# A graph-attention layer on one core: the prefetch of the adjacency shifted by three bodies, a shorter stretch for the coefficients, and the ring loaded between the last stores

## The chip, the cores and the metric

The kernel runs on one core of one Trainium2 chip. The metric is the device time of one execution in microseconds (us); lower is better. TensorE (PE) multiplies, VectorE (DVE), ScalarE (ACT) and GpSimd (POOL) work elementwise, and SyncE (SP) issues most of the DMAs. Every time below comes from one profiled execution of the kernel before the change or from its timed runs.

## The reference

One layer of graph attention with a layer norm ahead of it, on 8192 nodes with 256 features and 4 heads of 64:

```python
h = jnp.maximum(_layernorm(x, axis=-1), 0.0)
hp = (h @ W).reshape(n, HEADS, OUT_DIM)
e_src = einsum('nhd,hd->nh', hp, a_src);  e_dst = einsum('nhd,hd->nh', hp, a_dst)
scores = leaky_relu(e_src[:, None, :] + e_dst[None, :, :], 0.2)
scores = where((adj > 0)[:, :, None], scores, -inf)
alpha = softmax(scores, axis=1)
out = x + einsum('ijh,jhd->ihd', alpha, hp).reshape(n, 256)
```

`adj` is a dense 8192 x 8192 matrix of int32 (268 MB), nearly all zeros. The exponential of a leaky ReLU of a sum is one of two products of a factor of i and a factor of j, depending on the sign of the sum. So the kernel never builds the scores: it multiplies two 0/1 masks (sum positive, sum negative, each ANDed with the adjacency) by weights that depend on j alone, and scales the rows of the result.

## The kernel before, in words

**Sizes.** The output rows i are cut into 8 blocks of 1024 (`NI`), the summed index j into 32 pairs of 128 (`NT`), and 8 such pairs make a body (`BT`), so that a head has 4 bodies (`NB`) and the main loop has 8 blocks x 4 heads x 4 bodies = 128 bodies of 8 steps. `n` counts bodies, `g` counts heads of blocks (0 to 31).

**Stage 1, projection** (L432 to L446, L618 to L632, L886 to L912). 32 steps t, two rows of 128 nodes each: ACT normalises (L419), PE transposes (L883), DVE copies (L615), PE projects (L896), ACT stores `hsb` and the two scores `sd` (L425, L443). From t = 9 on each step also takes one tile of the adjacency of block 0: SP loads it as int32 (`load_tile`, two DMAs of 512 KB, L237), DVE turns it into bytes in two halves (`convert`, L593), PE transposes it (L876), ACT stores it in `adjT` (L430). `raw` and `nat` have two slots each, so SP's next load waits for a conversion. 23 of the 32 tiles of block 0 are made this way, the 24th right after.

**Stage 2, coefficients** (L633 to L700, L447 to L459). From the scores come the maximum over nodes (with one operation of GpSimd, L343), exponentials on ACT, and on DVE a long line of small dependent operations: `coef` (rows' factors), `gg` (the weights' factors), `bias`, `meta` (the thresholds that travel with the weights) and `den` (the weights' last columns in two f16 parts).

**Stage 3, packing** (L258 to L269, L350 to L361, L460 to L476, L705 to L741, L921 to L936). 32 packs in 8 rounds of 4 (`NPB` buffers). For each, DVE scales rows of `hsb` (`scaled_rows`, L711, two outputs of 128x512 in one instruction), ACT rounds them to f16 (L465, twice), PE forms what was lost (L926, L931), ACT and DVE write these low parts (L470, L722), GpSimd copies the meta columns (L354) and two columns of `den` (L357), and SP stores the pack of 550 KB to DRAM (L265). A buffer is used again when its store has landed (`pk_st`). Two of the buffers are the ring `wslot` itself, one lies in `raw`, one in `minus`. In each round one more tile of block 0 is loaded, converted (L601), transposed and stored (L475): tiles 24 to 31.

**Between.** After the last store SP waits for the first two, loads the four slots of the ring from `pack` (L274), and loads one more tile (L276). PE fills the accumulators with ones (L940). ACT begins with the first comparisons.

**Stage 4, main loop** (L278 to L315, L478 to L503, L743 to L808, L946 to L980). Each step: ACT (and for 3 of 8 steps partly DVE, L752) compares the scores against thresholds (L491), DVE ANDs with `adjT` (`plus_mask`, L769) and derives the other mask (`minus_mask`, L777), PE multiplies (L966, 32 matmuls of 130 columns). In the first body of each head ACT copies the accumulators of the head before (`sums_out`, L515), and DVE and GpSimd finish it. The first body of all does that too, for a head that does not exist (that is what the ones are for). In the first 7 blocks each body also prefetches two tiles of the next block: SP transposes the converted tile by DMA (L296) and loads a further one (L237), DVE converts (L608). In the last block nothing is prefetched. `turned` counts the transposes that have landed.

Order is set by semaphores alone; each engine works through its own list.

## Time and profile before

| | |
|---|---|
| runs | 2111.43, 2112.34, 2115.20 us (median 2112.34) |
| the profiled execution | 2111.34 us, of which the profile's span is 2109.8 us |
| busy: PE, ACT, DVE, POOL | 2017.0 (96%), 1950.3 (92%), 1867.9 (89%), 192.1 us (9%) |
| DMA | 536 MB, 254 GB/s on average |
| stages 1, 2, 3, between, 4, the end | to 126.7, 142.9, 225.0, 237.0, 2097.9, 2109.8 us |

The 1.5 us between span and time lie outside what the profile records. The shares of busy time are averages over stages with different limits: PE is never idle in the main loop and often idle ahead of it.

### The profile page before, as it was taken

To read this page: it belongs to the slowest core of one execution; us is meant where nothing else is said; L and a number is where in the kernel's file an instruction comes from. 1 tells how busy PE (TensorE), PEld (TensorE's weight loads), DVE (VectorE), ACT (ScalarE), POOL (GpSimd) and SP (SyncE) were. 2 spreads that over 40 slices of the span, in tenths; PEclk is the share of its full clock that TensorE was granted. 3 is DMA by queue.
4 is the path that set the end of the run, shared out by engine and by line. 5 is a ranking of instruction groups with operands and counts; after the bars stand their busy time and mean duration, and the time that the engine had idled before them with its cause. 6 is when DMAs were issued, how large, how long until landed. Compare 5 with 4: busy or idle time off the path is not lost.

```text
span 2109.8 us, 92662 instructions
## 1 busy us (share of the span) xinstructions
PE 2017.0 (96%) x33624; PEld 1969.3 (93%) x33624; DVE 1867.9 (89%) x3194; ACT 1950.3 (92%) x2166; POOL 192.1 (9%) x272
## 2 busy tenths in 40 slices
PE   6866799999999999999999999999999999999998
PEld 4644699999999999999999999999999999999997
DVE  6778789999999999999999999999999999987875
ACT  4767999999999999999999999999999999999996
POOL 0024200000001000000010000100000100000000
PEclk9988899999999999999999999999999999999999
DMA  6869999999999999999999999999999999963332
GB/s 232 285 215 334 285 267 269 273 282 278 277 281 276 274 280 272 271 277 268 284 276 274 285 275 276 275 276 267 280 268 285 275 274 282 277 178 95 100 90 75
DMA packets 607771, 536.11 MB, mean 254 GB/s; under 512 B 256256, under 2 KB 520960, under 8 KB 607744
## 3 DMA queue, kind: packets, MB, share of 16 engines
q1 hardware_dynamic: 601600, 519.03, 86.2%
q0 software_dynamic: 6144, 16.79, 2.6%
q8 instruction: 10, 0.16, 0.0%
q14 instruction: 17, 0.14, 0.0%
HBM read 450.44 MB, written 26.54 MB: 226 GB/s over the span
## 4 chain that ended last, share of the span: by engine, by line
PE 90%; DMA 4%; DVE 2%; issue 1%; ACT 1%; SPq 0%; POOL 0%; DVEq 0%; ACTq 0%; POOLq 0%
PE acc L966 88%; DMA pack<-raw 2%; DMA raw<-in_adj_dram 2%; PE acc L896 1%; DVE nat L593 0%; PE acc L926 0%; PE acc L883 0%; DVE plus L615 0%; SPq L237 0%; DVE minus L551 0%; PE acc L931 0%; ACT raw L465 0%; ACT plus L491 0%; ACT adjT L430 0%; ACT accs L515 0%
## 5 line engine op out<-in xcount | busy, mean ns | idle before, releaser
L491 ACT ACTIVATE plus<-srep,hbias 128x1024 int8<-128x1024 f32 x1664 | 1738.2, 1157 | 5.7 <-PE acc L966 1.4
L966 PE MATMUL acc<-wslot,plus 128*128 128x130 f16 x16384 | 1096.7, 220 | 10.8 <-ACT accs L515 10.8
L966 PE MATMUL acc<-wslot,minus 128*128 128x130 f16 x16384 | 1096.5, 220 | 0.0
L966 PEld LDWEIGHTS acc<-wslot,plus 128*128 128x128 fp8e5 x16384 | 970.8, 98 | 13.9 <-issue 11.0
L966 PEld LDWEIGHTS acc<-wslot,minus 128*128 128x128 fp8e5 x16384 | 971.4, 98 | 0.0
L769 DVE SCALAR_TENSOR_TENSOR plus<-plus,wslot,adjT 128x512 uint32<-128x512 uint32 x1024 | 723.9, 745 | 92.8 <-DMA wslot<-pack 59.9
L777 DVE TENSOR_SCALAR minus<-plus 128x512 uint32<-128x512 uint32 x1024 | 400.3, 426 | 42.8 <-PE acc L966 42.6
L752 DVE TENSOR_SCALAR plus<-srep,wslot 128x1024 uint8<-128x1024 f32 x384 | 291.7, 760 | 34.4 <-DMA wslot<-pack 33.9
L608 DVE TENSOR_SCALAR nat<-raw 128x2048 uint8<-128x2048 int32 x224 | 274.8, 1227 | 0.0
L379 POOL COPY hbias<-bias 128x64 f32 x30 | 12.7, 422 | 1481.9 <-DVE osb L838 1481.9
L515 ACT ACTIVATE accs<-acc 128x390 f32<-128x390 f32 (+1 forms) x198 | 73.1, 477 | 62.7 <-PE acc L966 62.7
L376 POOL DMA_DIRECT2D out_dram<-osb x64 | 68.6, 1076 | 116.6 <-DVE osb L838 101.8
L896 PE MATMUL acc<-minus,plus 128*128 128x264 f32 x256 | 72.1, 405 | 6.5 <-DVE plus L615 5.9
L372 POOL DMA_DIRECT2D osb<-in_x_dram x64 | 61.2, 960 | 142.9 <-DMA out_dram<-osb 115.0
L896 PEld LDWEIGHTS acc<-minus,plus 128*128 128x128 f32 x256 | 44.2, 193 | 17.1 <-DVE plus L615 7.2
L593 DVE TENSOR_SCALAR nat<-raw 128x1024 uint8<-128x1024 int32 x48 | 32.9, 688 | 23.3 <-DMA raw<-in_adj_dram 23.3
L425 ACT ACTIVATE adjT<-acc 128x256 f32<-128x256 f32 x64 | 24.7, 386 | 31.1 <-PE acc L896 31.1
L816 DVE TENSOR_TENSOR accs<-accs 128x1040 f32<-128x1040 f32 x33 | 40.8, 1235 | 7.7 <-ACT accs L515 7.7
L926 PE MATMUL acc<-plus,ident 128*128 128x256 f32 x128 | 41.5, 455 | 0.6 <-issue 0.5
L821 DVE TENSOR_TENSOR accs<-accs,coef 128x1040 f32<-128x1040 f32 x33 | 40.8, 1235 | 0.0
L711 DVE TENSOR_TENSOR plus<-adjT,accs 128x1024 f32 (+1 forms) x32 | 38.9, 1220 | 1.6 <-DVE minus L722 1.1
L419 ACT ACTIVATE plus<-adjT,minus 128x256 f32<-128x256 f32 x64 | 38.6, 605 | 1.7 <-DVE minus L575 1.4
(110 smaller groups left out, 470.1 us busy)
## 6 DMA issues: line engine op xcount, KB each, us to landing
raw<-in_adj_dram SPq DMA_DIRECT2D x516, 512.0 KB, 4.7
wslot<-pack SPq DMA_DIRECT2D x516, 275.0 KB, 4.4
srep<-srow SPq DMA_DIRECT2D x33, 512.0 KB, 4.7
pack<-wslot SPq DMA_DIRECT2D x16, 550.0 KB, 6.6
adjT<-in_x_dram SPq DMA_DIRECT2D x4, 2048.0 KB, 17.8
osb<-in_x_dram POOLq DMA_DIRECT2D x64, 128.0 KB, 5.2
out_dram<-osb POOLq DMA_DIRECT2D x64, 128.0 KB, 4.3
pack<-raw SPq DMA_DIRECT2D x8, 550.0 KB, 7.5
```

What stands on the lines that cost most here:

```text
L372: pool.dma_start(osb[:, buf, b::2, :], rows_of(x_t, g, b)).then_inc(x_in, 16)
L376: pool.dma_start(rows_of(out_t, g, b), osb[:, buf, b::2, :]).then_inc(o_st, 16)
L491: ins = act.activation(cm[:, :, b].bitcast(mybir.dt.int8), srep[:, odd, :], ACT.Identity, bias=hbias[:, odd, r + b:r + b + 1], scale=HUGE)
L515: act.activation(accs[:, first_row:first_row + m, :], acc[:, k, 0:m * GP].rearrange("p (a g) -> p a g", a=m)[:, :, 0:GW], ACT.Copy).then_i ...
L608: dve.tensor_scalar(nat[:, s, :, :], raw[:, s, :, :], 0.0, float(0xF8), ALU.is_gt, ALU.mult).then_inc(nat_rdy, 1)
L752: dve.tensor_scalar(plus[:, tt % NC, :].rearrange("p (f b) -> p f b", b=2)[:, :, 1], srep[:, odd, :], wslot[:, s, XB:PKB].bitcast(f32)[:, ...
L769: dve.scalar_tensor_tensor(out=masked, in0=masked, scalar=wslot[:, s, XB:PKB].bitcast(u32)[:, j:j + 1], in1=adjT[:, ib % 2, tb * BT + tt, ...
L777: dve.tensor_scalar(minus[:, tt % NM, :].bitcast(u32), plus[:, tt % NC, :].bitcast(u32), 1, TWOS, ALU.logical_shift_right, ALU.bitwise_and ...
L816: dve.tensor_tensor(accs[:, :, 0:G1], accs[:, :, 0:G1], accs[:, :, G1:GW], ALU.add).then_inc(added, 1)
L896: ins = pe.matmul(acc[:, 2 + 2 * u + b, 0:WE], hnT[:, b, k * P:(k + 1) * P], wext[:, k, :], start=(k == 0), stop=(k == KC - 1))
L926: pe.matmul(lows(s)[:, k, :], ident[:, :], x32[:, s, 1, CT * k:CT * (k + 1), :].rearrange("p r g -> p (r g)"), start=True, stop=False, ski ...
L966: ins = pe.matmul(group(m, i), rows, wts[:, 2 * k + b, m, 0:GW], start=first and tt == 0 and b == 0 and i == rows_in(bank)[0], stop=False, ...
```

## The change

- The prefetch: 26 tiles of block 0 (`EARLY`) are made in the projection, at every t from 3 on but 9, 17 and 25 (`TILE_AT`). No tile is made in the packing. The last 6 come through the main loop's prefetch, whose bodies now work three bodies further behind (`BEHIND`): bodies 0 to 2 prefetch for block 0 itself, and bodies 112 to 114, in the last block, make the last tiles. The DVE's waits at the head of a block go; one at body 115 comes. Two tiles loaded over again at the end (a wrapped index) are no longer loaded.
- The coefficients: the square root and `cg` are computed during the projection; ACT touches Exp once (`warm`) ahead of its wait; the reciprocal of powers of two becomes an XOR of exponent bits; `gg` is formed head by head as the exponentials come. `den`, `meta`, `bias` and the last scaling of `coef` move from DVE to GpSimd, the last two behind the packing. DVE starts `scaled_rows` ahead of the masks of `meta`.
- The ring: packs 2 and 3 change places. In the last round SP waits for store 0 and loads ring slots 0 and 1 ahead of store 2, and waits for store 1 and loads slots 2 and 3 ahead of store 3. DVE waits for store 2 and no longer for store 3.
- The missing head: PE's ones go, and ACT's first body takes no sums; GpSimd sets `accs` to one instead. PE's first body waits for no sums. ACT's loop runs over pairs of heads.
- PE's projection is written out over all 32 t.

```diff
-    EARLY = 24
-    LAG = 10
+    TILE_AT = [t for t in range(3, NT) if t % 8 != 1]
+    EARLY = len(TILE_AT)
+    BEHIND = (NT - EARLY) // 2
...
+            def store_pack(c4, s):
+                hold(sp, hi_rdy, c4 * (2 * NPB) + (2 * s + 10))
+                hold(sp, lo_rdy, c4 * NPB + (s + 5))
+                hold(sp, lom_rdy, c4 * NPB + (s + 3))
+                hold(sp, meta_cp, c4 * (3 * NPB) + (3 * s + 3))
...
-                    if s == 1:
-                        hold(sp, nat_rdy, c4 + (EARLY + 3))
-                        load_tile(c4 + (EARLY + 1), 0)
...
+            for s in range(NPB):
+                store_pack(H * NCH // NPB - 1, s)
+                if s > 0 and s < 3:
+                    sp.wait_ge(pk_st[s - 1], 16 * (H * NCH // NPB + 1))
+                    for k in range(2 * s - 2, 2 * s):
+                        sp.dma_start(wslot[:, k, :], pack[0, k, :, :]).then_inc(w_slot[k], 16)
+            sp.wait_ge(pk_st[3], 16 * (H * NCH // NPB + 1))
+            load_tile(EARLY + 1, 1)
...
-                            hold(sp, nat_rdy, n * 2 + (NT + s + 3))
+                            hold(sp, nat_rdy, n * 2 + (EARLY + s + 3))
...
             pool.wait_ge(g_rdy, 1)
+            pool.tensor_copy(den1[0], gg1).then_inc(pseq, 1)
+            pool.tensor_scalar(hs[:, :, 0:2 * SLOTT], dd, -1.0, None, ALU.mult).then_inc(pseq, 1)
+            pool.tensor_copy(hs[:, :, 2 * SLOTT:METAW]..., pat...).then_inc(pseq, 1)
+            pool.wait_ge(pseq, 5)
+            pool.tensor_tensor(den1[1], gg1, den1[0], ALU.subtract).then_inc(pseq, 1)
+            pool.wait_ge(pseq, 6)
...
+            pool.tensor_scalar(bias..., dd, HUGE, None, ALU.mult).then_inc(bias_rdy, 1)
+            pool.wait_ge(bias_rdy, 1)
+            for buf in range(2):
+                pool.tensor_copy(hbias[:, buf, :], bias[:, buf, :]).then_inc(hb_rdy[buf], 1)
+
             pool.wait_ge(meta_cp, 3 * H * NCH)
-            pool.wait_ge(coef_rdy, 2)
+            pool.wait_ge(hb_rdy[1], 1)
+            pool.wait_ge(x32_rdy, H * NCH)
+            pool.memset(accs[:, :, :], 1.0).then_inc(out_rdy, 6)
+            cf = coef[:, 1:, :, 0]
+            pool.wait_ge(coef_rdy, 1)
+            pool.tensor_scalar(cf, cf, 2.0 ** -12, None, ALU.mult).then_inc(coef_rdy, 1)
...
+                if t - 1 in TILE_AT:
+                    store_T(TILE_AT.index(t - 1))
+            store_T(EARLY - 1)
+
+            act.activation(warm, rstd[:, 0:1], ACT.Exp, scale=0.0)
...
-                        if first and tt == 4:
-                            sums_out(g)
+                    if sums and tt == 4:
+                        sums_out(g)
...
-            link(dve.reciprocal(pw, pw))
+            link(dve.tensor_scalar(pw.bitcast(u32), pw.bitcast(u32), 0x7F800000, None, ALU.bitwise_xor))
...
+            dve.wait_ge(sT_st, 16)
+            scaled_rows(0, 0)
+            scaled_rows(0, 1)
...
-                        if tt == BT - 1:
-                            dve.wait_ge(turned[1], ib * (NT // 2 * 16) + 32)
...
+                    if not prep and isinstance(tb, int) and tb == BEHIND:
+                        for s in range(2):
+                            dve.wait_ge(turned[s], n * 16 + 16)
...
-                    hold(dve, turned[0], ib * (NT // 2 * 16) + 16)
-                    hold(dve, turned[1], ib * (NT // 2 * 16) + 16)
...
-            dve.wait_ge(pk_st[3], 16 * (H * NCH // NPB + 1))
+            dve.wait_ge(coef_rdy, 2)
+
+            dve.wait_ge(pk_st[2], 16 * (H * NCH // NPB + 1))
...
-            for bank in range(6):
-                for r in rows_in(bank):
-                    ins = pe.matmul(group(bank // 3, r), identb[:, :], oneb[:, :], start=(r % 3 == 0), stop=False,
-                                    skip_group_check=True)
-                if bank < 5:
-                    ins.then_inc(bank_done, 1)
-            ins.then_inc(zero_done, 1)
```

## Rows read from the trace of the kernel before

**Rows 1.** The chain that ended last, in order of time: start us, us, what.

```profile
236.97 1860.86 PE acc L966 x32742
```

**Rows 2.** Stretches: length, busy us (x instructions) by engine, PE clock, DMA share, GB/s.

```profile
34.00:45.00 11.00, 11.00 (x58) 8.01 (x57) 7.50 (x27) 8.43 (x25) 0.00 (x0) 1.00 0.01 4
45.00:126.70 81.70, 70.79 (x452) 52.77 (x450) 57.69 (x145) 58.77 (x138) 0.00 (x0) 1.00 0.85 276
142.90:225.00 82.10, 55.78 (x264) 37.02 (x264) 67.62 (x73) 60.61 (x105) 46.95 (x99) 0.84 0.96 301
400.00:1900.00 1500.00, 1500.00 (x26423) 1497.47 (x26421) 1392.01 (x2319) 1453.78 (x1498) 116.74 (x130) 1.00 0.97 272
1900.00:2098.00 198.00, 198.00 (x3495) 197.83 (x3493) 150.84 (x271) 181.47 (x187) 9.52 (x12) 1.00 0.33 93
```

**Rows 3.** DVE in the projection, in order of time: start us, us, engine, line.

```profile
22.66 0.42 DVE L615 COPY plus<-acc 128x256 f32<-128x256 f32 x1 [1.15 <-issue]
...
45.10 0.42 DVE L615 COPY plus<-acc 128x256 f32<-128x256 f32 x1 [0.47 <-PE acc L883]
...
53.11 0.69 DVE L593 TENSOR_SCALAR nat<-raw 128x1024 uint8<-128x1024 int32 x1 [1.90 <-DMA raw<-in_adj_dram]
...
125.59 0.69 DVE L593 TENSOR_SCALAR nat<-raw 128x1024 uint8<-128x1024 int32 x1 [1.67 <-DMA raw<-in_adj_dram]
```

**Rows 4.** ACT and DVE in the coefficients' stretch, in order of time.

```profile
133.24 0.33 ACT L454 ACTIVATE accs<-accs,small 128x64 f32<-128x64 f32 x1
...
134.49 1.75 DVE L661 RECIPROCAL accs<-accs 128x256 f32<-128x256 f32 x1
...
138.16 0.29 DVE L674 TENSOR_SCALAR accs<-accs 128x256 uint32<-128x256 uint32 x1
...
141.97 1.29 DVE L593 TENSOR_SCALAR nat<-raw 128x1024 uint8<-128x1024 int32 x2
143.18 3.49 DVE L711 TENSOR_TENSOR plus<-adjT,accs 128x1024 f32<-128x1024 f32 x3
```

**Rows 5.** POOL, in order of time.

```profile
1.42 1.94 POOL L331 MEMSET wslot<- 128x2200 uint32 x1
...
143.96 0.49 POOL L354 COPY wslot<-minus 128x12 uint32 x1 [3.41 <-DVE nat L593]
144.40 2.39 POOL L357 COPY wslot<-accs 128x16 f16 x2
...
150.54 1.19 POOL L354 COPY minus<-minus 128x12 uint32 x1
```

**Rows 6.** Instructions of L357, L711, L722: duration ns min/median/max, first and last start.

```profile
L357 POOL COPY wslot<-accs x32: 248/256/1297, 144.4 to 216.2; 128x16 f16 x32
...
L711 DVE TENSOR_TENSOR plus<-adjT,accs x32: 1206/1220/1226, 143.2 to 216.7; 128x1024 f32 x28, 128x1024 f32<-128x1024 f32 x4
...
L722 DVE TENSOR_TENSOR wslot<-plus,wslot x16: 681/690/715, 146.6 to 217.8; 128x512 f16<-128x512 f32 x16
```

**Rows 7.** SP's queue: first issue us, us to the last, of so many DMAs.

```profile
148.17 2.36 SPq L265 DMA_DIRECT2D pack<-wslot  x2
...
156.77 1.69 SPq L265 DMA_DIRECT2D pack<-wslot  x2
...
217.44 1.98 SPq L265 DMA_DIRECT2D pack<-wslot  x2
```

**Rows 8.** Issue to landing of all 32 pack stores (L265).

```profile
DMA to landing us min/median/max: 3.2/6.9/8.9
```

**Rows 9.** The start of the main loop, in order of time.

```profile
226.11 2.47 SPq L274 DMA_DIRECT2D wslot<-pack  x4
...
234.02 1.41 DVE L769 SCALAR_TENSOR_TENSOR plus<-plus,wslot,adjT 128x512 uint32<-128x512 uint32 x2 [10.11 <-ACT plus L491]
...
236.35 2.16 ACT L515 ACTIVATE accs<-acc 128x390 f32<-128x390 f32 x6
236.97 1.89 PE L966 MATMUL acc<-wslot,plus 128*128 128x130 f16 x16 [10.84 <-ACT accs L515]
```

More of the change, by code:

```diff
@@ new lines, in at_head, with at_body @@
+            def at_head(g, odd):
+                hold(act, s_ld[odd], (g // 2) * 16 + 16)
+                hold(act, hb_rdy[odd], g // 2 + 1)
+            def at_body(odd, g, tb, sums=False):
+                n = g * NB + tb
+                for tt in range(BT):
+                    r = 2 * (tb * BT + tt)
+                    hold(act, steps, n * BT + (tt + 1))
+                    cm = plus[:, tt % NC, :].rearrange("p (f b) -> p f b", b=2)
+                    for b in range(2):
+                        if b == 0 or tt not in DVE_CMP:
+                            ins = act.activation(cm[:, :, b].bitcast(mybir.dt.int8), srep[:, odd, :],
+                                                 ACT.Identity, bias=hbias[:, odd, r + b:r + b + 1],
+                                                 scale=HUGE)
+                    ins.then_inc(cmp_act, 1)
+                    if sums and tt == 4:
+                        sums_out(g)
@@ L505, in sums_out, with to_next @@
+            def to_next(g, odd):
+                for tb in range(1, NB):
+                    at_body(odd, g, tb)
+                at_head(g + 1, 1 - odd)
+                at_body(1 - odd, g + 1, 0, True)
             def sums_out(g):
@@ L517, in sums_out @@
                                    ACT.Copy).then_inc(out_rdy, 1)
-            act.wait_ge(zero_done, 1)
             act.wait_ge(lo_rdy, H * NCH + NPB)
-            act.wait_ge(meta_cp, 3 * H * NCH)
-            blocks(act, body)
+            at_head(0, 0)
+            at_body(0, 0, 0)
+            with act.Fori(0, NI * H // 2 - 1) as gp:
+                for odd in range(2):
+                    to_next(gp * 2 + odd, odd)
+            to_next(NI * H - 2, 0)
+            for tb in range(1, NB):
+                at_body(1, NI * H - 1, tb)
             sums_out(NI * H)
@@ L958, in body @@
                             hold(pe, masks_rdy, n * BT + (tt + 1))
-                        if first and tt == 0:
+                        if first and tt == 0 and taken:
                             hold(pe, out_rdy, g * 6 + (bank + 1))
```

256 lines of the change are left out of this document (99 added, 157 removed).

## The prediction

> **What bounds the kernel now.** I read the chain of waits in order of time first. From 236.97 us it is one piece, PE's L966 for 1860.86 us [rows 1]: the main loop is PE's, without a gap. The busy time by stretch says how firmly: from 400 to 1900 us PE is busy all of the time, ACT 97%, DVE 93% at a DMA share of 0.97. In the last block, where no tile is prefetched, DVE falls to 76% and DMA to 0.33, and PE is still busy throughout [rows 2]. So prefetching more or less does not move the loop, as long as DVE keeps its 7%. What can move is the 237 us ahead of the loop.
>
> There, three things. In the projection DVE waits for tiles: the conversions that waited start at 53.11 and, 20 tiles later, at 125.59 [rows 3], 3.62 us a tile, while a step without a tile takes (45.10 - 22.66) / 9 = 2.49 us [rows 3], and from 34 to 45 us the DMA engines lie idle with two tiles already loaded [rows 2]. In the coefficients' stretch one engine at a time works; it ends when DVE starts L711 at 143.18 [rows 4]. In the packing DMA is at a share of 0.96 [rows 2]: a store lands after 6.9 us in the median, 3.2 us at best [rows 8], and a round takes (217.44 - 156.77) / 6 = 10.1 us [rows 7]. DVE's two instructions a pack, 1.22 and 0.69 us [rows 6], would need 7.7 us a round.
>
> **The change part by part.** The times are those of the profiled execution, counted to PE's first product.
>
> *Projection.* 26 tiles instead of 23, from t = 3. That step starts at 22.66 + 3 x 2.49 = 30.1; both first tiles have landed by 34, the first, I take it, by 31. Then 25 intervals of 3.62 us reach 121.5. The three steps without a tile cost 2.49 us each if nothing hides them and nothing if the loads fill the gap; I take 1 us each: 124.5, against 125.59: **-1.1**. Ends: 3.4 us a tile with the gaps hidden -9 (I use -5, since the conversions' own chain stays), nothing hidden and a start at 33 gives +5.
>
> *Coefficients, on DVE.* The reciprocal (1.75 us) becomes an operation like L674 (0.29). Of the 6.9 us from its end at 136.24 to 143.18 [rows 4] only the last two factors of `gg` and one product stay on the way, about 0.9 us by L674; eight `gg` operations lie under the exponentials, ten others move behind the first two `scaled_rows` or to GpSimd, the conversion goes. 1.5 + 6.9 - 0.9 = 7.5: **`scaled_rows` starts 7.5 us earlier**, with the term above at 134.6. The early Exp gains nothing: two `store_T` still stand before the table load, as now.
>
> *Coefficients, on GpSimd.* This takes most of it back. The first store needs `meta` and `den`. GpSimd may begin after DVE's first two `scaled_rows` (2.4 us) and five small operations (1.5): at 138.5. Four operations follow. None is in the trace on POOL. From below, DVE's price for such sizes: 0.3 to 0.7 us each, 1.7 together; from above, four times the 1.94 us of a memset over 2200 columns [rows 5], 7.8. I take 2.4, since at that memset's rate 512 columns take 0.45 and 256 half of it, with the two-operand one dearer. But GpSimd shares with a busy DVE: its copy of 128x16 takes 0.25 us in the median and up to 1.30 [rows 6], and the first three copies of the packing took 2.83 us (143.96 to 146.79) while DVE ran L711 [rows 5]. So each of the four also waits up to one L711, say 0.8 us: 138.5 + 2.4 + 3.2 = 144.1, the three copies 2.8: first store at **147.0**, against 148.17. DVE alone would have allowed 139.6, five us behind its first `scaled_rows` as now (143.18 [rows 4] to 148.17 [rows 7]). Behind this wait stand the copies of all later packs on POOL, on SP every store, and with them ACT's second round.
>
> *Packing.* Each round loses one tile: its two loads of 512 KB beside four stores of 550 KB, one conversion, eight transposes and one copy of ACT. A store now lands nearer 3.2 to 4 us than 6.9. The second round's first store comes 3.2 us (landing) and 2.9 us (ACT, PE, ACT) after the first: 153.1, against 156.77. Then DVE's 7.7 us bounds the round from below. GpSimd's three copies a pack took 2.2 us per pack in the dense stretch (143.96 to 150.54 for three [rows 5]), 8.8 a round. I take 8.2. Six rounds: last round's first store at **202.3** against 217.44. Ends: 7.7 a round, and today's 10.1 if DMA was not what set it.
>
> *Between.* Today DVE's L769 starts 16.6 us after the last round's first store (217.44 to 234.02 [rows 7, 9]), since store 3 and the ring (issued at 226.11 [rows 9]) run together behind a tile load. After: store 0 lands some 4 us after issue, two ring slots go out, store 2 follows at about 5.5 us instead of 4 and lands within 5.5: DVE may start at **11.0**. That SP wait holds stores 2 and 3 back by 1.5 us; it would cost that much were store 2 not still ahead of today's store 3. Hidden in these 11 us: GpSimd's `bias`, two `hbias` (by 7), its memset of `accs` (1.94 us by L331 [rows 5]) and the scaling of `coef`, and ACT's comparisons from 7 on. If GpSimd falls 3 us behind, they set the start.
>
> *The missing head.* PE waits today until 236.97, 2.95 us after DVE's start, because ACT's six copies begin at 236.35 [rows 9]. After, it follows DVE by one L769, 0.75 us. Some is paid again: DVE then has less lead over PE while it still does the six steps of the epilogue in that body. I put 1.0 us back.
>
> PE starts at 202.3 + 11.0 + 0.75 = 214.0 instead of 236.97: -22.9, with 1.0 back **-21.9**.
>
> *Main loop.* 115 bodies prefetch instead of 112: 6 more conversions, 6 DMA transposes and 12 loads of 512 KB there, four wrapped loads fewer. They take DVE some 7 us, hidden under PE, as seven blocks of the same work are today [rows 2]. Were the cover gone they would cost 7. Tile 27 is loaded after store 3 lands, about 16 us after the last round's first store, and wanted at about 22. The wait at body 115 comes once; a transpose there is issued after PE's fourth step of body 114, 7 us before PE needs the mask: nothing, at most 2. The removed waits at block heads were no gap of PE: no gain.
>
> Sum: 2111.34 - 21.9 = 2089.4, of which 1.5 us lie outside the span; this execution was 1 us under the median. I say **2090**.
>
> **The rivals.**
>
> *GpSimd out of the way* (faster still). If its four operations take the lower bound and slip between DVE's, the second round's first store comes at 149 and rounds take 7.7: 195.2, PE at 206 to 207: 2081 to 2083. For it: POOL is busy 47 of 82 us now; against: the 1.30 us copies [rows 6].
>
> *The round stays long.* If the round of 10.1 us is the chain of waits and PE's low clock (0.84 on average in the packing [rows 2]) more than DMA, six rounds take 60.6: 213.7, PE at 225.4, -10.6 after the give-back: 2101. Against it: landings of 6.9 where 3.2 is possible [rows 8].
>
> *DVE is held by GpSimd.* Should each of the 12 copies of a round stop DVE for its 0.25 us, a round takes 7.7 + 3.0 = 10.7 us: 217.3, PE at 229: 2105. Against it: DVE's own durations do not stretch, 1206 to 1226 ns [rows 6]. The Trainium skill, in SBUF — State Buffer, section "SBUF: two separate sides", calls the port pair of VectorE and GpSimd an exclusive lock: a DVE operation with two SBUF inputs and a GpSimd operation that reads SBUF exclude each other, whoever came first keeping the pair for its whole instruction. By that rule this rival would be the sum. The trace bears out half of it, GpSimd's waiting.
>
> *GpSimd paces the packing* (slower). If every one of its three copies waits out a DVE operation, (1.22 + 0.69) / 2 and 0.25 of its own, a pack takes 3.6 us and a round 14.4: 239.5, PE at 251: 2127. It decides from 12 us a round on, 3 us a pack (236.97 - 11.75 - 153.1 over six). For it: the first pack took 2.8 us. Against: the stall it makes idles DVE and so frees GpSimd.
>
> *The loop pays.* If the three shifted bodies starve PE at the start, the 7 us above and some waits for tiles 26 to 31 return: 2099.
>
> **How the numbers follow.** Chances: the forecast 0.50 (2084 to 2096 by the ends of its terms taken together in part); GpSimd out of the way 0.14; the round stays long, or the loop pays, 0.22; DVE held 0.04; GpSimd pacing near 12 us a round, where nothing is won, 0.05; above that, slower, 0.05. The range of 2080 to 2106 takes in all but the fast end of the second case and the last two, some 0.15. A change of 0.2%, 4.2 us, is about what a measurement of this kernel can tell from none. Faster by more: 0.50 + 0.14 + 0.22 + 0.04 = 0.90; same 0.05; slower 0.05.
>
> **What would show it.** PE's first L966 at about 214; the first pack store near 147 with POOL as its releaser; `scaled_rows` at about 135; rounds of 8.2 us with landings under 5 us and a DMA share below 0.9 in the packing; DVE's first mask of the loop 11 us after the last round's first store; the main loop 1860 us long, PE without a gap. Wrong would be a loop longer by over 3 us, or rounds of 10 us with short landings (then the chain of engines, not DMA, set them).

## The result and the profile after

The changed kernel takes 2103.98 us, median of 6 runs (2103.19 to 2105.75), beside 2113.17 for the kernel before (2111.43 to 2115.20): a ratio of 0.9957, 95% interval 0.9944 to 0.9970. It is faster, by 9.2 us where 22 were forecast. The profiled execution took 2103.27 us (before 2111.34), its span is 2101.7. The time lies inside the range given, but 13.9 us off the sum. The text below goes after these 13.9 us.

The chain that ended last in the changed kernel: start us, us, what.

```profile
125.59 5.48 DMA raw<-in_adj_dram
...
145.65 6.68 issue
152.33 2.25 POOL minus L366
...
183.18 1.15 POOL minus L382
184.60 3.31 DMA pack<-minus
...
210.45 5.31 DMA pack<-wslot
216.93 4.88 DMA pack<-minus
223.95 75.29 PE acc L961 x1280
299.32 1790.47 PE acc L961 x31462
```

Against [rows 1] TensorE starts its loop at 223.95 instead of 236.97, 13.0 us earlier. And the loop is longer: two pieces, with 0.08 us lost between them, that end at 2089.79, 1865.84 us after the start instead of 1860.86. The 6.68 us of "issue" at 145.65 is the line on which most of the study hangs: the chain runs through a wait for which the profile shows no releaser. In the packing, from 168 to 208 us, the chain holds GpSimd's copies (L379, L382), the time between them, and a single landing of a store, the 3.31 us shown.

Stretches of the changed kernel, in the columns of [rows 2].

```profile
34.00:45.00 11.00, 9.09 (x60) 7.00 (x60) 8.16 (x24) 7.25 (x20) 0.00 (x0) 1.00 0.74 241
45.00:126.00 81.00, 68.92 (x446) 52.95 (x445) 58.62 (x153) 58.91 (x140) 0.00 (x0) 1.00 0.82 267
158.00:212.00 54.00, 39.43 (x156) 24.16 (x156) 45.49 (x51) 43.91 (x80) 47.67 (x88) 0.85 0.76 293
400.00:1900.00 1500.00, 1500.00 (x26357) 1493.74 (x26354) 1391.30 (x2316) 1451.81 (x1496) 122.79 (x130) 1.00 0.98 275
```

The DMA engines now work from 34 us on, as meant (share 0.74 where it was 0.01). In the packing their share fell from 0.96 to 0.76.

VectorE of the changed kernel in the projection and the coefficients' stretch; L630 is now the conversion, L684 `scaled_rows`.

```profile
32.46 0.69 DVE L630 TENSOR_SCALAR nat<-raw 128x1024 uint8<-128x1024 int32 x1 [0.44 <-DMA raw<-in_adj_dram]
...
131.10 0.69 DVE L630 TENSOR_SCALAR nat<-raw 128x1024 uint8<-128x1024 int32 x1 [1.99 <-DMA raw<-in_adj_dram]
...
141.12 2.36 DVE L684 TENSOR_TENSOR plus<-adjT,accs 128x1024 f32<-128x1024 f32 x2
```

The last conversion that waits starts at 131.10, 5.5 us later than in [rows 3]. From it to `scaled_rows` it is 10.0 us, 17.6 before [rows 3, 4].

GpSimd of the changed kernel behind VectorE's last coefficient operation.

```profile
144.97 0.61 POOL L365 CAST accs<-accs 128x512 f16<-128x512 f32 x1 [10.15 <-DVE accs L729]
152.33 2.25 POOL L366 TENSOR_SCALAR minus<-accs 128x256 f32<-128x256 f32 x1 [6.75 <-issue]
...
155.03 1.15 POOL L371 TENSOR_TENSOR accs<-accs 128x512 f16<-128x512 f32 x1
156.81 0.20 POOL L379 COPY wslot<-minus 128x12 uint32 x1 [0.63 <-POOL accs L371]
```

The cast for `den` starts at once; the product for `meta` behind it stands idle for 6.75 us. SP's queue then reads so:

```profile
157.90 1.61 SPq L277 DMA_DIRECT2D pack<-wslot  x2
...
163.58 2.37 SPq L277 DMA_DIRECT2D pack<-wslot  x2
...
210.45 1.59 SPq L277 DMA_DIRECT2D pack<-wslot  x2
215.78 0.83 SPq L289 DMA_DIRECT2D wslot<-pack  x2
216.93 0.40 SPq L277 DMA_DIRECT2D pack<-minus  x1
```

The first pack store leaves 9.7 us later than in [rows 7], the last round's first one 7.0 us earlier: a round takes (210.45 - 163.58) / 6 = 7.8 us instead of 10.1. From its issue to its landing a store takes 3.2 us in the median (3.5 for those from `raw`), where [rows 8] has 6.9.

The loop's start, to be held against [rows 9]:

```profile
222.94 1.42 DVE L777 SCALAR_TENSOR_TENSOR plus<-plus,wslot,adjT 128x512 uint32<-128x512 uint32 x2 [7.74 <-issue]
```

TensorE follows at 223.95, 1.0 us behind; before it was 2.95.

### The profile page after: what moved, and what is told of

Read it like the earlier page. It is cut to its first block, busy times and chain, and to the rows that moved or that the text cites. A ratio compares the mean times of both kernels' runs of the same rounds, so it can differ in the third digit from the quotient of the medians.

```text
span 2101.7 us, 91660 instructions
## 1 busy us (share of the span) xinstructions
PE 2016.1 (96%) x33560; PEld 1965.1 (94%) x33560; DVE 1861.5 (89%) x3190; ACT 1943.2 (92%) x2155; POOL 211.2 (10%) x278
## 4 chain that ended last, share of the span: by engine, by line
PE 90%; DMA 3%; issue 2%; DVE 1%; SPq 1%; POOL 1%; ACT 1%; POOLq 0%; DVEq 0%; ACTq 0%
PE acc L961 89%; DMA raw<-in_adj_dram 2%; PE acc L906 1%; SPq L244 1%; SPq L250 0%; DMA pack<-minus 0%; DVE nat L630 0%; ACT adjT L466 0%; DVE minus L588 0%; POOL minus L382 0%; POOL wslot L382 0%; DMA pack<-wslot 0%; DVE plus L645 0%; POOL wslot L379 0%; DMA pack<-raw 0%
## 5 line engine op out<-in xcount | busy, mean ns | idle before, releaser
L523 ACT ACTIVATE plus<-srep,hbias 128x1024 int8<-128x1024 f32 x1664 | 1738.4, 1156 | 10.1 <-PE acc L961 8.8
L961 PEld LDWEIGHTS acc<-wslot,plus 128*128 128x128 fp8e5 x16384 | 971.2, 98 | 17.0 <-issue 10.1
L638 DVE TENSOR_SCALAR nat<-raw 128x2048 uint8<-128x2048 int32 x230 | 281.6, 1225 | 0.0
L630 DVE TENSOR_SCALAR nat<-raw 128x1024 uint8<-128x1024 int32 x52 | 35.7, 686 | 19.9 <-DMA raw<-in_adj_dram 19.9
L893 PE MATMUL acc<-ident,plus 128*128 128x128 f32 x128 | 26.6, 292 | 16.2 <-DVE small L621 9.2
L930 PEld LDWEIGHTS acc<-plus,ident 128*128 128x128 f32 x128 | 26.2, 227 | 15.7 <-DVE plus L684 10.0
```

The costliest lines, as they stand in the source:

```text
L523: ins = act.activation(cm[:, :, b].bitcast(mybir.dt.int8), srep[:, odd, :], ACT.Identity, bias=hbias[:, odd, r + b:r + b + 1], scale=HUGE)
L638: dve.tensor_scalar(nat[:, s, :, :], raw[:, s, :, :], 0.0, float(0xF8), ALU.is_gt, ALU.mult).then_inc(nat_rdy, 1)
L930: pe.matmul(lows(s)[:, k, :], ident[:, :], x32[:, s, 1, CT * k:CT * (k + 1), :].rearrange("p r g -> p (r g)"), start=True, stop=False, ski ...
L961: ins = pe.matmul(group(m, i), rows, wts[:, 2 * k + b, m, 0:GW], start=first and tt == 0 and b == 0 and i == rows_in(bank)[0], stop=False, ...
```

## The experiments

Line numbers differ by a few from kernel to kernel. "The loop" is the time from TensorE's first product to the start of ScalarE's last sums: 1860.95 us before, 1865.93 after. Single stages are read from one execution each. The kernel before stood beside each set: 2113.89 us (E1 to E4), 2114.57 (E5 to E8), 2113.77 (E9 to E12), 2113.87 (E13 to E15).

**E1: is GpSimd's first tensor_scalar slow?** A tiny one on scratch, 4 us into the kernel:

```diff
+            pool.memset(small[:, 30:31], 1.0).then_inc(warm_rdy, 1)
+            pool.wait_ge(warm_rdy, 1)
+            pool.tensor_scalar(small[:, 31:32], small[:, 30:31], -1.0, None, ALU.mult).then_inc(warm_rdy, 1)
             pool.wait_ge(dmax_rdy, 1)
             pool.partition_all_reduce(dmax, cmax, P, bass.bass_isa.ReduceOp.max).then_inc(D_rdy, 1)
```

> The changed kernel with one GpSimd tensor_scalar on a single column run early, ahead of the wait for the maximum. In the changed kernel the first tensor_scalar of GpSimd (128x256) begins 6.75 us after the operation before it and ends 9 us after it; the first store is at 157.9 us. Theory A, the first use of an operation of GpSimd is dear: the wait goes, the first store moves to 151 or earlier, PE's first product from 224 to 217 to 220, the time falls by 4 to 7 us. Theory B, GpSimd is shut out while DVE's two-operand instructions follow each other without a gap: nothing moves, first store at 157 to 158, time the same within 1 us.

2104.47 us, ratio 0.9956 [0.9939, 0.9973]. GpSimd's rows:

```profile
4.77 0.23 POOL L361 TENSOR_SCALAR small<-small 128x1 f32<-128x1 f32 x1
...
153.31 1.78 POOL L370 TENSOR_SCALAR minus<-accs 128x256 f32<-128x256 f32 x1 [7.23 <-issue]
```

The wait is still there. I read this as support for the rival, that VectorE, which runs two-operand instructions back to back from 145.68 to 153.85 in the changed kernel, shuts GpSimd out. That reading was wrong, as E8 and E9 show: between the two rows stands the all-reduce over partitions.

**E2: are the steps without a tile dear?**

```diff
-    TILE_AT = [t for t in range(3, NT) if t % 8 != 1]
+    TILE_AT = list(range(6, NT))
```

> The changed kernel with the 26 tiles at t = 6 to 31 without a gap, instead of t = 3 to 31 without 9, 17, 25. Theory, steps without a tile stand on the path in full because both slots are full and DMA waits: the last conversion starts at 127 to 128.5 us instead of 131.1, all that follows 3 us earlier, time lower by about 3 us. Rival, the rate of loading alone sets the end: the last conversion stays at 130.5 or later, or goes up by the later start, time the same.

2106.78 us, ratio 0.9970 [0.9957, 0.9982]. The first conversion starts at 37.77, the last at 134.23 instead of 131.10. The gaps are not what makes the projection long: without them the tiles come 3.86 us apart, and from the first conversion to the last it is 96.5 us instead of 98.6, which the later start more than takes back.

**E3: does the ring between the last stores hold them up?**

```diff
                 store_pack(H * NCH // NPB - 1, s)
-                if s > 0 and s < 3:
-                    sp.wait_ge(pk_st[s - 1], 16 * (H * NCH // NPB + 1))
-                    for k in range(2 * s - 2, 2 * s):
-                        sp.dma_start(wslot[:, k, :], pack[0, k, :, :]).then_inc(w_slot[k], 16)
+            for s in range(2):
+                sp.wait_ge(pk_st[s], 16 * (H * NCH // NPB + 1))
+                for k in range(2 * s, 2 * s + 2):
+                    sp.dma_start(wslot[:, k, :], pack[0, k, :, :]).then_inc(w_slot[k], 16)
```

> The changed kernel with the ring's loads behind all four last stores, as before the change. Theory, the wait on SP holds store 2 back by 3 us and DVE's start waits for that store's landing: store 2 is issued some 3 us after the last round's first store instead of 6.5, DVE starts 10.5 to 11 us after it instead of 12.5, time lower by 1.5 to 2 us. Rival, the ring then lands later than the store and sets the start: 12.5 us or more, time the same or up to 2 us longer.

2103.11 us, ratio 0.9945 [0.9929, 0.9962]. From the last round's first store to VectorE's first mask it is 10.4 us instead of 12.5: the wait on SP costs 2 us. The projection happened to be 2 us later in this execution (last conversion 133.09), and the time is the changed kernel's within the interval.

**E4: TensorE's projection written out, alone on the kernel before.**

```diff
-            with pe.Fori(0, LAG // 2) as t2:
+            for t2 in range(LAG // 2):
...
-            with pe.Fori(LAG // 2, NT // 2 - 1) as t2:
+            for t2 in range(LAG // 2, NT // 2 - 1):
```

> The kernel before the change with nothing changed but PE's projection written out over t instead of looped. The main loop of the kernel before lasts 1860.9 us from PE's first product to its last, that of the changed one 1865.9. Theory A, it is the place of PE's program, which the written-out projection moves: the loop here lasts 1864 to 1867 us and the time rises by 3 to 5 us. Theory B, it is the shifted prefetch or ACT's new loop: the loop stays at 1860 to 1862 us and the time is the same.

2115.72 us, ratio 1.0009 [0.9999, 1.0018]; the loop is 1861.77. VectorE's last conversion that waits, here and (second fence) in E6 below, whose projection is that of the kernel before unchanged:

```profile
130.60 0.69 DVE L593 TENSOR_SCALAR nat<-raw 128x1024 uint8<-128x1024 int32 x1 [1.70 <-DMA raw<-in_adj_dram]
```

```profile
127.78 0.69 DVE L599 TENSOR_SCALAR nat<-raw 128x1024 uint8<-128x1024 int32 x1 [1.03 <-DMA raw<-in_adj_dram]
```

The kernel before has 125.59 [rows 3]. So one and the same projection varies by 2.2 us from execution to execution, and the written-out one is 2.8 to 5.0 us later. The whole time does not tell such a difference from none. Writing it out did not lengthen the loop here.

**E5: more lead for VectorE over TensorE.**

```diff
+            pe.wait_ge(masks_rdy, 2)
             body(0, 0, True, False)
```

> The changed kernel, with TensorE's first product held until VectorE has made its second mask, so that TensorE starts about 2 us later behind VectorE. Theory A (the loop is 5 us longer because VectorE has less lead over TensorE in the first bodies, and both stumble over it later): the loop shrinks from 1865.9 to between 1861 and 1863 us, and the time stays within 2 us of the changed kernel's 2104 or falls by up to 3. Rival B (the loop is longer because of what is in it: ScalarE's other loop, or the shifted prefetch): the loop stays at 1865 to 1867, TensorE starts 2 us later, and the time is 1 to 2 us more.

2107.97 us, ratio 0.9972 [0.9960, 0.9983]. TensorE starts 2.3 us behind VectorE's first mask, and the loop is 1866.60. The theory of the lead falls.

**E6: the missing head alone, on the kernel before** (no product of ones and no sums for it, `accs` set by GpSimd, ScalarE's loop regrouped):

```diff
-            act.wait_ge(zero_done, 1)
...
+            pool.memset(accs[:, :, :], 1.0).then_inc(out_rdy, 6)
...
-                        if first and tt == 0:
+                        if first and tt == 0 and taken:
```

> The kernel before with only the part of the missing head: no product of ones and no sums for a head before the first, accs set by GpSimd, ScalarE's loop regrouped by heads. Theory A (lead, or ScalarE's regrouped loop): TensorE starts 1.5 to 3 us earlier than the 237 of before, and the loop grows from 1861 to 1864 to 1867, so the time is within 3 us of before. Rival B (the shifted prefetch makes the loop longer): the loop stays at 1861 to 1862 and the time falls by 1.5 to 3 us.

2113.55 us, ratio 0.9995 [0.9986, 1.0005]. TensorE follows VectorE's first mask by 1.03 us instead of 2.95, and the loop is 1862.27: 1.3 us longer, about the give-back forecast. That the shorter lead makes it is not shown: E6 also takes TensorE's 16 products of ones out of its program, and only 0.6 of the 1.3 us fall in the first two heads. Neither ScalarE's regrouped loop nor the lead makes the other 3.7 us.

**E7: E2 with TensorE's projection as a loop again.**

```diff
-            for t in range(NT):
-                project(t)
+            with pe.Fori(0, 3) as t2:
+                for u in range(2):
+                    project(t2, u, False)
...
+            with pe.Fori(4, NT // 2 - 1) as t2:
+                for u in range(2):
+                    project(t2, u, True)
```

> The changed kernel with the tiles of e2_no_gaps (one at every step from 6 on) and TensorE's projection as a loop again, instead of 32 steps written out. Theory A (the written-out program of TensorE costs 5 to 6 us in the projection, as e4 has it): the last conversion starts at 126 to 129.5 us instead of 135.2 in e2_no_gaps, the first scaled_rows 5 to 8 us earlier than the 144.3 there, and the time is 4 to 7 us less than that of e2_no_gaps, near 2100. Rival B (the projection is paced by the tiles' loads, however it is written): last conversion at 133 to 136, time within 2 us of e2_no_gaps.

2101.77 us, ratio 0.9935 [0.9919, 0.9952], 5.0 less than E2. But the last conversion starts at 132.66, not between 126 and 129.5: the expected gain in the projection is there for 1.6 us only. What changed is what I had not asked about: the main loop takes 1863.21 us instead of 1866.08, though nothing in it was touched.

**E8: the four coefficient operations back on VectorE.**

```diff
-            pool.tensor_copy(den1[0], gg1).then_inc(pseq, 1)
-            pool.tensor_scalar(hs[:, :, 0:2 * SLOTT], dd, -1.0, None, ALU.mult).then_inc(pseq, 1)
...
+            link(dve.tensor_copy(den1[0], gg1))
+            dve.tensor_scalar(hs[:, :, 0:w4], mag, -1.0, None, ALU.mult)
...
+            dve.tensor_tensor(den1[1], gg1, den1[0], ALU.subtract).then_inc(g_rdy, 1)
```

> The changed kernel with the four operations on the coefficients that it gives to GpSimd (two for den, two for meta) done by VectorE, behind the first two scaled_rows. Theory A (GpSimd's 128x256 product is shut out for as long as VectorE runs two-operand instructions back to back, so the chain costs 11 us instead of the 5.6 forecast): the first pack store leaves at 149 to 151 us instead of 157.9, TensorE starts at 217 to 219 instead of 224, and the time falls by 4 to 7 us. Rival B (the chain's length is of no weight, since VectorE works through the packing at its own pace): VectorE has about 2 us more to do, the first store gains but the last round's first store stays at 210 to 212, and the time is the same or 1 to 2 us more.

2102.94 us, ratio 0.9942 [0.9926, 0.9959]. The first store leaves 8.8 us behind the first `scaled_rows` instead of 16.8, the last round's first store at 206.69 instead of 210.45, and yet TensorE starts at 223.73. VectorE and GpSimd at the end of the packing:

```profile
210.05 0.69 DVE L737 TENSOR_TENSOR raw<-plus,raw 128x512 f16<-128x512 f32 x1 [1.50 <-ACT raw L494]
222.73 1.42 DVE L778 SCALAR_TENSOR_TENSOR plus<-plus,wslot,adjT 128x512 uint32<-128x512 uint32 x2 [11.99 <-ACT plus L515]
```

```profile
216.86 0.89 POOL L379 TENSOR_SCALAR bias<-accs 128x256 f32<-128x256 f32 x1 [7.29 <-issue]
```

GpSimd's product for `bias` now waits 7.29 us, and VectorE is idle from 210.74 on. This cannot be a VectorE that shuts it out. In the changed kernel the same `bias` waited 0.32 us: there another tensor_scalar had gone before it. The wait had moved to whichever tensor_scalar comes first behind the all-reduce.

**E9: the tiny tensor_scalar behind the all-reduce.**

```diff
+            pool.memset(small[:, 30:31], 1.0).then_inc(warm_rdy, 1)
             pool.partition_all_reduce(dmax, cmax, P, bass.bass_isa.ReduceOp.max).then_inc(D_rdy, 1)
+            pool.wait_ge(warm_rdy, 1)
+            pool.tensor_scalar(small[:, 31:32], small[:, 30:31], -1.0, None, ALU.mult).then_inc(warm_rdy, 1)
```

> The changed kernel with one tiny tensor_scalar on GpSimd (128x1, on scratch), right behind its all-reduce over partitions, where GpSimd then has nothing to do for 10 us. Theory C (GpSimd's first tensor_scalar after the all-reduce waits some 7 us of its own, whatever VectorE does: in e8 it waited 7.3 us with VectorE idle for the last 6): the tiny one takes that wait, the 128x256 product of L366 starts within 2 us of the end of the copy before it instead of 6.75, the first pack store leaves at 150 to 152 us instead of 157.9, the last round's at 204 to 207 instead of 210.5, TensorE starts at 217 to 221, and the time falls by 3 to 6 us. Rival A (VectorE's back-to-back two-operand instructions shut GpSimd out): the tiny one runs at once, L366 still starts 6 to 8 us late, and the time is that of the changed kernel.

2104.09 us, ratio 0.9949 [0.9933, 0.9966]. GpSimd:

```profile
141.53 0.39 POOL L361 PARTITION_ALL_REDUCE small<-small  x1 [5.61 <-issue]
149.02 0.26 POOL L363 TENSOR_SCALAR small<-small 128x1 f32<-128x1 f32 x1 [7.10 <-issue]
150.23 0.61 POOL L369 CAST accs<-accs 128x512 f16<-128x512 f32 x1 [0.95 <-DVE accs L733]
150.81 0.89 POOL L370 TENSOR_SCALAR minus<-accs 128x256 f32<-128x256 f32 x1
```

The tiny operation on one column takes the wait, 7.10 us, and the large one behind it none. But the memset that I had put ahead of the all-reduce gave that one a wait of 5.61 us of its own, and `scaled_rows` came at 146.38. The time says nothing; the rows say that the wait belongs to the first tensor_scalar behind the all-reduce, whatever its size and whatever VectorE does.

**E10: E8 with E9's tiny operation.**

> e8 (the four coefficient operations back on VectorE) with the tiny tensor_scalar of e9. Theory C: in e8 the wait came back at GpSimd's tensor_scalar for bias, 7.3 us ahead of ScalarE's first comparisons; here it is gone, ScalarE's comparisons start within 2 us of the last pack's copies instead of 8, the loop's first mask comes 10 to 12 us after the last round's first store instead of 16, TensorE starts at 217 to 219.5, and the time falls by 3 to 6 us below e8's 2102.9. Rival (the wait before bias belongs to the end of GpSimd's loop, not to its first tensor_scalar): the 7 us stay, TensorE starts at 222 to 224, time as e8.

2100.38 us, ratio 0.9940 [0.9923, 0.9956]. `bias` now starts without a wait behind the last copies, the first mask comes 11.5 us after the last round's first store (16.0 in E8), TensorE at 220.34, 3.4 us earlier than in E8, although `scaled_rows` still pays for the memset (144.91). The time is 2.6 us below E8's, a little less than expected.

**E11: E7, E9's tiny operation and E3 together.**

> The changed kernel with three repairs: tiles at every step from 6 on with TensorE's projection as a loop (e7), the tiny tensor_scalar behind the all-reduce (e9), and the ring loaded after the four last stores (e3). If C holds and the gains add: last conversion at 131 to 134, first store at 151 to 153, TensorE's start at 217 to 220, a loop of 1862 to 1864, and a time of 2093 to 2098. If A holds: TensorE's start at 223 to 225, 2099 to 2102.

2098.64 us, ratio 0.9925 [0.9909, 0.9942]; TensorE starts at 221.93, the loop takes 1863.26. Start and time fall short of what was expected; the all-reduce still waits 5.71 us.

**E12: 100 waits that are already met, in TensorE's program ahead of the loop.**

```diff
+            for _ in range(100):
+                pe.wait_ge(nident_rdy, 1)
             pe.wait_ge(lom_rdy, H * NCH + 2)
```

> The changed kernel with 100 waits that are already met put into TensorE's program ahead of the main loop, where TensorE waits for the masks anyway. Theory L (the 4 to 5 us that the loop grew by depend on where the loop's code lies in TensorE's program: e7 differs from e2 in TensorE's code alone and its loop is 2.9 us shorter): the stalls of 0.1 us at the starts of the second and third body of a head go or move, and the loop is 1861 to 1864 us, or it grows further. Rival M (what goes on in the loop on the other engines makes them): the loop stays at 1865 to 1868 with the same stalls.

2101.88 us, ratio 0.9940 [0.9923, 0.9957]. The loop takes 1864.26 us. ScalarE takes a head's sums once a head, so the distance of two such rows is the time of a head. The kernel before, the changed one and E12:

```profile
818.90 2.22 ACT L515 ACTIVATE accs<-acc 128x390 f32<-128x390 f32 x6 [1.66 <-PE acc L966]
877.02 2.22 ACT L515 ACTIVATE accs<-acc 128x390 f32<-128x390 f32 x6 [1.66 <-PE acc L966]
```

```profile
808.15 2.22 ACT L547 ACTIVATE accs<-acc 128x390 f32<-128x390 f32 x6 [1.66 <-PE acc L961]
866.49 2.22 ACT L547 ACTIVATE accs<-acc 128x390 f32<-128x390 f32 x6 [1.65 <-PE acc L961]
```

```profile
868.76 2.22 ACT L547 ACTIVATE accs<-acc 128x390 f32<-128x390 f32 x6 [1.67 <-PE acc L963]
926.90 2.22 ACT L547 ACTIVATE accs<-acc 128x390 f32<-128x390 f32 x6 [1.66 <-PE acc L963]
```

58.12 us for this head before, 58.34 after, 58.14 with 100 instructions put in that do nothing. The last 30 of the 32 heads take 1744.12, 1747.96 and 1745.01 us; that E12's loop falls by only 1.7 us in all is because its first two heads take 1.3 us more. TensorE's own rows show where the 0.2 us go: in the changed kernel a group of 16 products comes some 0.1 us late 41 times where a body begins that is not a head's first (22 of these at a head's second body, 14 at its third, 5 at its fourth); in E12 that is gone but for one. One more such delay at the second body all three share, 30 times each. E7, E11, E14 and E15, whose projection is a loop on TensorE, have none of the 41 or one.

**E13: the tiny operation without E9's fault** (its scratch is set at the start of the kernel):

```diff
+            pool.memset(small[:, 30:31], 1.0).then_inc(warm_rdy, 1)
+            pool.wait_ge(warm_rdy, 1)
             pool.wait_ge(dmax_rdy, 1)
             pool.partition_all_reduce(dmax, cmax, P, bass.bass_isa.ReduceOp.max).then_inc(D_rdy, 1)
+            pool.tensor_scalar(small[:, 31:32], small[:, 30:31], -1.0, None, ALU.mult).then_inc(warm_rdy, 1)
```

> The changed kernel with the tiny tensor_scalar right behind GpSimd's all-reduce, as in e9, but its scratch set at the start of the kernel, so that nothing stands between the wait for VectorE and the all-reduce (in e9 a memset stood there, and the all-reduce then waited 5.6 us). Theory C (GpSimd waits some 7 us ahead of its first tensor_scalar after the all-reduce, and 5 to 6 ahead of the all-reduce behind other work, each hidden only where GpSimd is idle just then): the all-reduce runs at once, scaled_rows starts at 141 to 143.5, the tiny operation takes 7 us of GpSimd's idle time, L366 starts within 2 us of the copy's end, the first pack store leaves 10.5 to 11.5 us after the first scaled_rows (16.8 in the changed kernel), TensorE starts at 218 to 221, and the time falls by 3 to 5 us below the changed kernel's. Rival: the later rounds take back what the first gains (GpSimd's copies and VectorE meet in them), and the time is within 2 us of the changed kernel's.

2099.90 us, ratio 0.9938 [0.9921, 0.9955]. GpSimd, and SP's first stores of the first and the last round:

```profile
135.26 0.39 POOL L362 PARTITION_ALL_REDUCE small<-small  x1 [130.60 <-DVE small L672]
142.56 0.62 POOL L363 TENSOR_SCALAR small<-small 128x1 f32<-128x1 f32 x1 [6.91 <-issue]
145.71 0.61 POOL L369 CAST accs<-accs 128x512 f16<-128x512 f32 x1 [2.53 <-DVE accs L733]
146.29 0.89 POOL L370 TENSOR_SCALAR minus<-accs 128x256 f32<-128x256 f32 x1
```

```profile
152.94 2.60 SPq L278 DMA_DIRECT2D pack<-wslot  x2
...
206.33 1.78 SPq L278 DMA_DIRECT2D pack<-wslot  x2
```

The 6.91 us pass while GpSimd has nothing to do. The first store leaves 11.1 us behind `scaled_rows` (141.86) instead of 16.8, the last round's 4.1 us earlier, TensorE starts at 219.63, 4.3 us earlier, and the time falls by 4.1 us below the changed kernel's. The intervals of the two ratios overlap a little (0.9944 to 0.9955), but no run of one kernel reaches a run of the other (2099.27 to 2102.27, and 2103.19 to 2105.75), and the stages say the same: the gain is not given back.

**E14: E13, E7 and E3 together; E15: the same with E8.**

> e13 with TensorE's projection as a loop (e7) and the ring loaded last (e3). By the sum of the parts: TensorE starts at 216 to 219, the loop is 1862.5 to 1864 us long, the time 2092 to 2096. If the parts do not add: 2097 to 2100, as e11.

> e14 with the four coefficient operations on VectorE (e8). By the sum of the parts: first store 9 us after the first scaled_rows instead of 11, TensorE starts 1 to 2 us earlier than in e14, at 214.5 to 217.5, time 2090 to 2095, and 1 to 2 us below e14. If VectorE paces the packing and its 1.7 us more come back: the same as e14 within 1 us.

E14 takes 2095.03 us, ratio 0.9910 [0.9894, 0.9927]; E15 2093.29 us, ratio 0.9903 [0.9886, 0.9919]. E15 is 10.7 us below the changed kernel and 20.6 below the one before. TensorE starts at 219.72, a little later than expected, and at 217.57; their loops take 1862.37 and 1862.19 us, their first mask comes 10.9 us after the last round's first store, and in E15 the first store leaves 8.8 us behind `scaled_rows`.

## Why the prediction was wrong

Four steps of the sum failed. The projection took the rate of the tiles as fixed (6.6 us missed); the four operations on GpSimd were priced by size and by waiting for VectorE, without the 6.75 us for which one of them stood idle (4.4); TensorE's own program was taken to cost the main loop nothing (4.0); and the wait for the ring between the last stores was thought to cost nothing against before (1.5). One of the steps that came out near its number, the packing, did so partly by luck.

The stages of the profiled executions, in us:

| | forecast | before | after | E13 | E15 |
|---|---|---|---|---|---|
| last conversion that waits | 124.5 | 125.59 | 131.10 | 131.84 | 132.92 |
| first `scaled_rows` | 134.6 | 143.18 | 141.12 | 141.86 | 142.94 |
| first store | 147.0 | 148.17 | 157.90 | 152.94 | 151.78 |
| last round's first store | 202.3 | 217.44 | 210.45 | 206.33 | 205.65 |
| VectorE's first mask | 213.3 | 234.02 | 222.94 | 218.63 | 216.57 |
| TensorE's first product | 214.0 | 236.97 | 223.95 | 219.63 | 217.57 |
| loop | 1862.0 | 1860.95 | 1865.93 | 1866.21 | 1862.19 |
| profiled time | 2089.4 | 2111.34 | 2103.27 | 2099.27 | 2093.19 |

*Projection: forecast -1.1, measured +5.5; this is 6.6 of the 13.9 us.* The start missed by 1.5 us (32.46 for 31), the three steps without a tile by some 2 together (their intervals average 5.4 us beside 3.74 for the rest, so 1.7 us each where I put 1), and the pace by 3: 3.74 us a tile instead of 3.62. The 3.62 came from one execution; E6, with the same code, has 3.75. The step that failed is the one that took the rate of the tiles as fixed and TensorE's written-out program as free. What paces the tiles stays open: E2 without the gaps and E7, E14 and E15 with a loop on TensorE all wait for their last tile until 132.7 to 134.2 us, and E4 alone makes the written-out program dear.

*Coefficients on VectorE: forecast -7.5, measured -7.6* (17.59 to 10.02 us from the last conversion to `scaled_rows`). This step held.

*Coefficients on GpSimd: the first store 12.4 us behind `scaled_rows` forecast, 16.8 measured; 4.4 us.* The four operations were priced by their size and by their waiting for VectorE. Measured, one of them waited 6.75 us for reasons of its own, and E13 puts the price at that: once GpSimd pays it while idle, the first store comes 11.1 us behind `scaled_rows`, even below the forecast. The rival theory of mine after the result, VectorE shutting GpSimd out, fell with E8. The trace of before has no tensor_scalar on GpSimd, but it did show a wait of this look, ahead of the first affine_select at the kernel's start, where it holds up nothing that counts (VectorE's first copy starts at 22.66 before and 22.79 after). The kernel before and, second, the changed one:

```profile
15.05 0.28 POOL L338 TENSOR_SCALAR_AFFINE_SELECT ident<-ident 128x128 f32<-128x128 f32 x1 [11.12 <-issue]
```

```profile
4.08 0.30 POOL L354 TENSOR_SCALAR_AFFINE_SELECT ident<-ident 128x128 f32<-128x128 f32 x1 [0.30 <-issue]
```

E4 and E6, which like the kernel before run no tensor_scalar on GpSimd behind the all-reduce, have 10.23 and 10.54 us there; all the others, which run one, have 0.30. It looks as if what the all-reduce leaves behind on GpSimd lasted into the next execution unless a tensor_scalar comes after it; no run tests that.

By the Trainium skill, GPSIMD Engine Reference, section "2.1 Instruction dispatch", the first call to a freshly loaded GpSimd kernel pays for its load, about 6 us, with no instruction of its own in the profile. The trace agrees in kind: 6.75, 7.23, 7.29, 7.10 and 6.91 us of "issue" (changed kernel, E1, E8, E9, E13) ahead of the first tensor_scalar behind the all-reduce, and 5.61 (E9) ahead of the all-reduce itself where a memset stood right before it. That the time is a load of code no run here shows.

*Packing: 8.2 us a round forecast, 7.8 measured*, with landings of 3.2 us and a DMA share of 0.76; the term was 2.3 us better than forecast over six rounds, and the second round began 5.7 us behind the first, for 6.1. That DMA had set the 10.1 us of before held. The chain of before goes from landing to landing:

```profile
172.70 7.30 DMA pack<-raw
...
182.49 7.90 DMA pack<-raw
```

What the changed kernel has in their place are GpSimd's copies. From 168.16 to 186.09, nearly all of it with VectorE back to back, they take 9.0 us a round, close to the 8.8 of the prediction; where VectorE waits they are shorter (0.39 us for the two of L382 at 186.23, 1.86 at 180.59). VectorE's 7.7 us was no floor: back to back it does a pack in 1.74 us, 7.0 a round, since its instructions overlap by 0.15 a pack, and E15 has rounds of 7.5.

```profile
170.69 1.21 DVE L684 TENSOR_TENSOR plus<-adjT,accs 128x1024 f32 x1
171.82 0.68 DVE L736 TENSOR_TENSOR wslot<-plus,wslot 128x512 f16<-128x512 f32 x1
172.43 1.21 DVE L684 TENSOR_TENSOR plus<-adjT,accs 128x1024 f32 x1
```

So 8.2, chosen between 7.7 and 8.8, came near by some luck. The rivals "round stays long" and "DVE is held" are out; of "GpSimd paces" the price, 12 us a round and more, is out, but GpSimd is what the chain of the packing runs through.

*Between: 11.0 forecast, 12.5 measured; 1.5 us.* The chain passes through store 2 (216.93, landing 4.88 us later), which SP issued only after store 0 had landed. The forecast let store 0 land in 4 us, store 2 leave 5.5 behind it and land within 5.5; store 0 took 5.31, store 2 left after 6.5, and VectorE's first mask came 1.1 us behind its landing, for which the sum had nothing. The prediction named the wait and took it to cost nothing against before; E3, E14 and E15, with the ring behind the stores, have 10.4, 10.9 and 10.9.

*The missing head: forecast 0.75 us behind the mask and 1.0 given back; measured 1.0 and, in E6, 1.3.* The sizes held; that the give-back comes from the lead is not shown.

*Main loop: forecast unchanged but for the 1.0; measured +5.0; 4 us missed.* I looked for it in the lead (E5: no), in ScalarE's regrouped loop (E6: no) and in the shifted prefetch, which E14 and E15 contain in full and whose loops take 1862.2 to 1862.4. What remains is TensorE's program ahead of the loop: E7 (against E2) and E12 (against the changed kernel) change that alone, and the loop falls by 2.9 and 1.7 us, with the stalls of 0.1 us at the bodies' starts gone. The differences are small for single executions, but they repeat: the nine kernels with the changed kernel's projection on TensorE and no 100 waits have loops of 1865.8 to 1867.6 us (the changed one, E1, E2, E3, E5, E8, E9, E10, E13), the four with a loop 1862.2 to 1863.3 (E7, E11, E14, E15). That TensorE's instructions ahead of a loop set these stalls is shown; by what (where the loop's code comes to lie, or how it is fetched) is not, and E4, written out without such stalls, says that being written out is not enough. The rival "the loop pays" had the sign, by another mechanism (starved by shifted bodies at the start). The prediction asked what the other engines do to TensorE in the loop and not what its own code does.

Sum of the misses: 6.6 - 0.1 + 4.4 - 0.4 - 2.3 + 1.5 + 0.3 + 4.0 = 14.0, beside 13.9 measured. With the three repairs that the experiments point to (the wait hidden, the ring last, TensorE's projection as a loop) and the coefficients on VectorE, E15 comes within 4 us of the forecast; what it still lacks lies in the projection, where its last conversion is 8.4 us behind the forecast's.

## What to carry to other kernels

An operation that moves to GpSimd can cost some 7 us there, whatever its size, if one of another kind ran before it: here it was the first tensor_scalar behind an all-reduce over partitions, while cast and copies behind the same all-reduce had no such wait. A one-column operation of the same kind, put where GpSimd is idle, takes the wait off the path. A wait that the profile calls "issue" moves with the order of the instructions: try it with the suspected engine idle before blaming contention. And a loop that TensorE sets should be timed again after any edit of TensorE's program, also ahead of the loop.

## What the runs showed of the hardware that was not expected

- GpSimd waits 6.7 to 7.7 us ahead of its first tensor_scalar behind the all-reduce, in all 14 kernels that have one. The wait is hidden if the operation is next in its program while GpSimd is idle (6.91 us in E13). The same goes for the all-reduce: in E13 it starts at once behind VectorE, and with a memset between its semaphore wait and itself 5.5 to 5.7 us later (E9, E10, E11).
- A GpSimd operation of two operands stretches VectorE. In E13 GpSimd's 128x512 subtraction runs from 148.11 for 1.47 us, and VectorE's instruction that starts meanwhile takes 2.17 us where the next takes 1.21:

```profile
148.49 2.17 DVE L688 TENSOR_TENSOR plus<-adjT,accs 128x1024 f32 x1
150.59 0.68 DVE L740 TENSOR_TENSOR wslot<-plus,wslot 128x512 f16<-128x512 f32 x1
151.19 1.21 DVE L688 TENSOR_TENSOR plus<-adjT,accs 128x1024 f32 x1
```

  This is what the exclusive lock of the Trainium skill (SBUF — State Buffer, section "SBUF: two separate sides") would do, once in this kernel and for 1 us; GpSimd's copies of 128x16 did not stretch VectorE [rows 6].
- 100 waits already met, put ahead of the main loop, made TensorE's loop of 32 heads 1.7 us shorter (E12).
